# Attention in a graph and mixture-of-experts layer: values of four heads in 32-column tiles of TensorE, softmax denominators by a matmul of their own

**Profiler page.** The page is one execution under the profiler, slowest core; times in us unless marked ns, Lnnn a source line. Parts: engine busy times, 40 slices in busy tenths (PEclk is TensorE's granted clock), DMA queues, the critical chain, the costliest instruction groups (busy, mean ns, idle before and its releaser), DMA issues.

```text
span 1281.6 us, 15655 instructions
## 1 busy us (share of the span) xinstructions
PE 1152.0 (90%) x4984; PEld 622.1 (49%) x4985; DVE 766.3 (60%) x1388; ACT 476.1 (37%) x1028; POOL 399.0 (31%) x260
## 2 busy tenths in 40 slices
PE   6998878979899899999999999999999996988892
PEld 4543333434444444444444444444433244888881
DVE  8666985586747686766765675777305023444444
ACT  2200000000154444544545444544566651444440
POOL 8388872876301330122101120020002004343331
PEclk9999889989878999999999899999999997999986
DMA  5576756747301112111001001000000002111116
GB/s 206 209 270 259 252 183 207 264 144 272 121 2 37 52 35 107 38 35 25 23 14 36 13 18 44 1 18 1 1 1 16 3 1 62 56 55 54 55 45 209
DMA packets 45072, 110.22 MB, mean 86 GB/s; under 512 B 8853, under 2 KB 26301, under 8 KB 36541
## 3 DMA queue, kind: packets, MB, share of 16 engines
q1 hardware_dynamic: 39501, 98.21, 22.9%
q0 software_dynamic: 4352, 9.05, 2.1%
q10 hardware_dynamic: 1152, 2.10, 0.4%
HBM read 88.69 MB, written 12.22 MB: 79 GB/s over the span
## 4 chain that ended last, share of the span: by engine, by line
PE 64%; DVE 8%; issue 2%; ACT 2%; DMA 2%; POOL 1%; SPq 1%; POOLq 0%; DVEq 0%; ACTq 0%
PE ps L1283 20%; PE ps L1410 11%; PE ps L1306 11%; PE ps L1472 6%; PE ps L1491 4%; PE ps L1213 3%; DVE mx L1039 3%; PE ps L1483 2%; DMA kst<-result_rows 1%; POOL dispatched_rows L590 1%; PE ps L1316 1%; PE ps L1371 1%; PE ps L1454 1%; PE ps L1342 1%; PE ps L1351 1%
## 5 line engine op out<-in xcount | busy, mean ns | idle before, releaser
L1039 DVE TENSOR_REDUCE mx<-ps 128x1 f32<-128x512 f32 (+3 forms) x576 | 348.8, 641 | 167.6 <-PE ps L1306 133.6
L697 ACT ACTIVATE pb<-ps 128x512 f32<-128x512 f32 (+2 forms) x576 | 297.1, 560 | 312.1 <-PE ps L1410 240.6
L1283 PE MATMUL ps<-pb,v 128*64 128x512 f32 (+3 forms) x1152 | 297.4, 595 | 1.0 <-issue 0.9
L1306 PE MATMUL ps<-kst,qst 96*128 96x512 f32 (+3 forms) x576 | 257.6, 458 | 18.9 <-DVE mx L1039 10.9
L1213 PE MATMUL ps<-ring,gs 128*128 128x512 f32 x512 | 244.6, 617 | 8.5 <-DMA ring<-adj_t 5.6
L1410 PE MATMUL ps<-qst,kst 97*128 97x512 f32 (+2 forms) x576 | 237.0, 438 | 3.5 <-ACT pb L697 2.1
L571 POOL TENSOR_TENSOR acc_p<-acc_p,ring 128x1024 f32<-128x1024 f32 x80 | 200.2, 2502 | 25.6 <-DMA ring<-adj_t 17.6
L1306 PEld LDWEIGHTS ps<-kst,qst 96*128 96x128 f32 x576 | 111.3, 196 | 182.5 <-issue 131.2
L590 POOL DMA_INDIRECT dispatched_rows<-pay,slot x64 | 66.7, 1042 | 422.7 <-DVE slot L1097 405.6
L1410 PEld LDWEIGHTS ps<-qst,kst 97*128 97x128 f32 x576 | 109.1, 197 | 87.3 <-ACT pb L697 67.3
L1213 PEld LDWEIGHTS ps<-ring,gs 128*128 128x128 f32 x512 | 97.0, 197 | 108.5 <-issue 100.3
(11 more groups left out here) (195 smaller groups left out, 1147.4 us busy)
## 6 DMA issues: line engine op xcount, KB each, us to landing
ring<-adj_t SPq DMA_DIRECT2D x64, 1024.0 KB, 4.8
qst<-hl SPq DMA_DIRECT2D x96, 64.0 KB, 2.0
pb<-dispatched_rows SPq DMA_DIRECT2D x72, 66.0 KB, 1.9
kst<-result_rows SPq DMA_DIRECT2D x8, 512.0 KB, 7.6
kst<-hl SPq DMA_DIRECT2D x48, 64.0 KB, 2.0
w<-w_t SPq DMA_DIRECT2D x1, 2728.0 KB
cs<-cos_t SPq DMA_DIRECT2D x8, 256.0 KB, 3.6
cs<-sin_t SPq DMA_DIRECT2D x8, 256.0 KB, 4.4
```

The lines of the kernel that those rows point to most:

```text
L697: nc.scalar.activation(pb[:, u % PB, j, lo:CH], ps[:, (2 * u + j) % SB, lo:CH], ACT.Exp, scale=SCALE).then_inc(s_exp, 1)
L1039: nc.vector.reduce_max(mx[:, TPC * h + t, k:k + 1], bank[:, 0:w], X_AXIS).then_inc(free(o), 1)
L1283: last = nc.tensor.matmul(ps[2 * HD * j:2 * HD * j + 2 * HD, SB + pair, lo:CH], v1[:, st_, pair, :], pb[:, u % PB, j, lo:CH], start=(st_ = ...
L1306: last = nc.tensor.matmul(bank[:, 0:w], qst[0:STACK, c % QS, h, P * t:P * t + P], kst[0:STACK, h // 2, CH * k:CH * k + w], start=True, sto ...
```

**Starting point.**

| | before |
|---|---|
| median time of three runs | 1277.73 us (1277.14 to 1283.56) |
| span of the profiled execution | 1281.6 us |
| TensorE matmuls busy | 1152.0 us (90%), 4984 instructions |
| VectorE busy | 766.3 us (60%) |
| ScalarE busy | 476.1 us (37%) |
| GpSimd busy | 399.0 us (31%) |
| mean granted TensorE clock | 0.944 of full speed |
| values and denominators, 128x64 stationary | 1152 instructions, 297.4 us |
| scores, and scores for the maxima | 576 instructions, 237.0 us, and 576, 257.6 us |
| dispatch of rows by GpSimd | 64 instructions, 66.7 us, mean 1042 ns |
| 900 to 1000 us, the last chunk: TensorE, VectorE, ScalarE busy | 95.45, 29.22, 60.45 us |
| 700 to 800 us: TensorE, VectorE, ScalarE busy | 96.88, 66.49, 47.13 us |

**Computes.**

```python
# stage 1: aggregation over a 4096x4096 matrix
h = adj @ (features @ neigh_W.T) / (adj.sum(axis=1, keepdims=True) + 1.0)
x = x + concatenate([features, h], axis=-1) @ lin_W.T       # features = layernorm(x)
# stage 2: attention, on h = rmsnorm(u) * ln1_w, with u = layernorm(x)
q, k, v = rope(h @ wq.T), rope(h @ wk.T), h @ wv.T          # 4, 2, 2 heads of 32
scores = einsum('bhtd,bhsd->bhts', q, k) / sqrt(32)
scores = where(causal, scores, -1e30)
y = einsum('bhts,bhsd->bhtd', softmax(scores), v)
u = u + y @ wo.T
# stage 3: 8 experts, each row goes to its best 2
probs = softmax(flat @ router_w.T); tp, ti = top_k(probs, 2); tp = tp / sum(tp)
out = out + weights[:, e] * ((silu(flat @ w1[e].T) * (flat @ w3[e].T)) @ w2[e].T)   # every e
return x + u + out
```

**Patch.** Scores, exponentials and values go by pairs of key tiles: all 8 score matmuls of two key tiles (4 heads each), then the 8 value matmuls of the pair before, then the 8 denominator matmuls of the pair before that. `v1` holds the 32 value columns only; the values of the four heads go to the four 32-partition parts of one PSUM bank, and the denominators, a matmul with a 32-column stationary of ones for each head and key tile, to the same parts of a second bank. `DIRECT` names every pair of every chunk, so the GpSimd addition of two key tiles' probabilities, which the new code also has, is issued nowhere. The output now stands in PSUM as `wo` needs it; VectorE takes reciprocals of the whole 128x512 bank in four parts and multiplies once, and the transposes `to0`, `to1` and `ty` are gone. `pb` grows from 4x2 to 6x4 tiles of 512. To make room, the residual `xs` is stored to DRAM, the expert weights take its place later than before, and `xs` comes back as `x1b` in the expert stage, where VectorE adds `us` to it in eight parts instead of one instruction ahead of the experts. GpSimd issues its dispatches two behind each pair, not eight at once. The diff, cut to its core:

```diff
-WARM_TAIL = {"to0": 4, "ty": 6, "wo": 4, "ft": 20, "rt": 2, "cu": 22, "experts": 46}
+WARM_TAIL = {"wo": 22, "ft": 20, "rt": 2, "cu": 22, "experts": 46}
 X_PARTS = [(0, 1), (1, 4), (4, 8)]
-SPREAD = [54, 54, 51, 54, 54, 54, 54, 53]
-BEGIN = [0, 8, 8, 8, 8, 6, 8, 0]
-GAP = [0, 1, 1, 3, 2, 2, 2, 0]
-LATER = [0, 20, 20, 12, 20, 20, 20, 0]
+SPREAD = [54, 54, 54, 56, 57, 58, 58, 56]
+PROJ_AT, PROJ_GAP = 2, 2
+AFTER_SHARE = 0.6
...
-PB = 4
+PB = 6
+DIRECT = {c: tuple(range(2 * (c + 1))) for c in range(NCH)}
+DISPATCHES = 2
...
-        v1 = sb("v1", [P, TILES, NKV, 2 * HD])
+        v1 = sb("v1", [P, TILES, NKV, HD])
+        one32 = sb("one32", [P, HD])
...
-        pb = sb("pb", [P, PB, 2, CH])
+        pb = sb("pb", [P, PB, NH, CH])
         ta, tb = rec[:, 0, :], rec[:, 1, :]
         yT = sb("yT", [P, CH])
-        od = sb("od", [P, 2, CH])
-        rd = sb("rd", [P, 2, TPC, 2])
+        od = sb("od", [P, CH])
+        rd = sb("rd", [P, CH])
         pay = sb("pay", [P, 2, TPC, ROW])
         sqa = sb("sqa", [P, TPC, C])
-        yn = sqa[:, :, :].rearrange("p t (h d) -> p t h d", d=HD)
...
+        x1b = carve(TILES, C)
...
-        AFTER = ("to0", "to1", "ty", "wo", "sum", "ft", "rt", "rx", "cu")
-        BOTH = ("to0", "to1", "qa", "qb", "ty", "v", "wo", "sum", "kk", "ft", "rt", "rx", "cu")
+        DIVIDE = ("r0", "r1", "r2", "r3", "yd")
+        AFTER = DIVIDE + ("wo", "sum", "ft", "rt", "rx", "cu")
+        PROJECT = ("qa", "qb", "v", "kk")
...
-            thin = [(k, c - 1) for k in AFTER]
+            if c + 1 >= NCH:
+                return [("weights", e) for e in range(NE)]
+            among = scores(c + 1)
             if c + 2 < NCH:
-                thin = [(k, c + 2 if k in project else c - 1) for k in BOTH]
-            if c + 1 >= NCH:
-                return thin + [("weights", e) for e in range(NE)]
-            among = scores(c + 1)
-            for n, it in enumerate(thin):
-                found_at = BEGIN[c] + (GAP[c] + 1) * n + (LATER[c] if it[0] == "cu" else 0)
-                among.insert(min(found_at, len(among)), it)
+                for n, k in enumerate(PROJECT):
+                    among.insert(PROJ_AT + (PROJ_GAP + 1) * n, (k, c + 2))
             return among + [("mt", c + 1)]
+        def after_at(c, slots):
+            begin = 2 * 2 * NH
+            end = max(slots * SPREAD[c] / 64, begin + 2 * NH + 6)
+            rest = len(AFTER) - len(DIVIDE) - 1
+            return ([begin + 1 + 2 * n for n in range(4)] + [begin + 2 * NH]
+                    + [int(begin + 2 * NH + 1 + (end - begin - 2 * NH - 1) * AFTER_SHARE * n / rest) for n in range(rest)]
+                    + [int(end)])
...
+        direct = {steps_before(c) // 2 + m for c in range(NCH) for m in DIRECT[c]}
+        def adds_before(m):
+            return sum(k not in direct for k in range(m))
+        waiting = []
+        def behind_pair(m):
+            out = []
+            if m - 1 >= 0:
+                out += [("values", 2 * m - 2), ("values", 2 * m - 1)]
+                if m - 1 not in direct:
+                    out.append(("add", m - 1))
+            if m - 2 >= 0:
+                out.append(("den", m - 2))
+            for _ in range(DISPATCHES):
+                if waiting:
+                    out.append(waiting.pop(0))
+            return out
         for c in range(NCH):
             its = items_of(c)
-            n_units = 2 * TPC * (c + 1)
-            sent = 0
-            steps = []
-            for n in range(n_units):
-                unit = (c, n // 2, n % 2)
-                steps.append([("score",) + unit + (0,)])
-                steps.append([("score",) + unit + (1,), ("unit",) + unit])
-                if last_unit:
-                    steps.append([("values",) + last_unit])
-                last_unit = unit
-            for n, some in enumerate(steps):
-                ORDER += some
-                upto = min(len(its), len(its) * (n + 1) * 64 // (len(steps) * SPREAD[c]))
-                ORDER += its[sent:upto]
-                sent = upto
-        ORDER.append(("values",) + last_unit)
+            n_pairs = 2 * (c + 1)
+            slots = 2 * NH * n_pairs
+            sent = filled = 0
+            turns = list(zip(after_at(c, slots), [(k, c - 1) for k in AFTER])) if c else []
+            for mm in range(n_pairs):
+                m = steps_before(c) // 2 + mm
+                for sn in (2 * m, 2 * m + 1):
+                    for h in range(NH):
+                        ORDER.append(("score", sn, h))
+                        filled += 1
+                        upto = min(len(its), len(its) * filled * 64 // (slots * SPREAD[c]))
+                        ORDER += its[sent:upto]
+                        sent = upto
+                        while turns and turns[0][0] <= filled:
+                            it = turns.pop(0)[1]
+                            ORDER.append(it)
+                            if it[0] == "cu":
+                                waiting += [("dispatch", it[1], n) for n in range(2 * TPC)]
+                ORDER += behind_pair(m)
+                if mm == 0 and c:
+                    ORDER.append(("evacuate", c - 1))
+        ORDER += waiting
+        ORDER += [("values", N_STEPS - 2), ("values", N_STEPS - 1), ("evacuate", NCH - 1)]
+        for m in (N_PAIRS - 2, N_PAIRS - 1):
+            if m == N_PAIRS - 1 and m not in direct:
+                ORDER.append(("add", m))
+            ORDER.append(("den", m))
         ORDER += [(k, NCH - 1) for k in AFTER]
+        ORDER += [("dispatch", NCH - 1, n) for n in range(2 * TPC)]
...
+        def first_column(s):
+            c = chunk_of(s)
+            return max(0, P * (s - steps_before(c) - TPC * c))
...
+                if c == 1:
+                    await_read(sp, ("nat", NCH - 1))
+                    sp.dma_start(x1_rows, xs[:, :, :]).then_inc(s_spill, 16)
...
-                if c == 2:
-                    await_read(sp, ("hrow", NCH - 1))
-                    sp.dma_start(w13[:, :, :], w13_t).then_inc(s_moe, 16)
                 if c + 2 == NCH - 1:
                     sp.wait_ge(s_item, ITEM[("kk", NCH - 1)] + 1)
+                    sp.wait_ge(s_spill, 16)
+                    sp.dma_start(w13[:, :, :], w13_t).then_inc(s_w13, 16)
...
+            sp.dma_start(x1b[:, :, :], x1_rows).then_inc(s_x1b, 16)
...
-                if kind != "cu":
-                    continue
-                pool.wait_ge(s_slot, c + 1)
-                pool.wait_ge(s_cp, c + 1)
-                for t in range(TPC):
-                    for r in range(2):
-                        pool.indirect_dma_start(
-                            out=x_rows[:, :],
-                            out_offset=bass.IndirectOffsetOnAxis(ap=slot[:, r, t:t + 1].bitcast(mybir.dt.uint32), axis=0),
-                            in_=pay[:, r, t, :], in_offset=None).then_inc(s_disp, 16)
...
-            u = 0
             for o in ORDER:
-                if o[0] == "unit":
-                    _, c, st_, pair = o
-                    if u >= PB:
-                        act.wait_ge(s_pv, u - PB + 1)
-                    lo = max(0, P * (st_ - TPC * c))
-                    for j in range(2):
-                        act.wait_ge(s_qk, 2 * u + j + 1)
-                        nc.scalar.activation(pb[:, u % PB, j, lo:CH], ps[:, (2 * u + j) % SB, lo:CH], ACT.Exp,
-                                             scale=SCALE).then_inc(s_exp, 1)
-                    u += 1
-                    if c and (st_, pair) == (0, 0):
-                        evacuate(c - 1)
-                elif o[0] == "to0" and o[1] == NCH - 1:
-                    evacuate(NCH - 1)
-                    nc.scalar.activation(warm[:, 0:1], eps6[:, :], ACT.Sqrt).then_inc(s_warm, 1)
+                if o[0] == "score":
+                    _, sn, h = o
+                    if sn >= PB:
+                        act.wait_ge(s_den, (sn - PB) // 2 + 1)
+                    lo = first_column(sn)
+                    n = NH * sn + h
+                    act.wait_ge(s_qk, n + 1)
+                    nc.scalar.activation(pb[:, sn % PB, h, lo:CH], ps[:, n % SB, lo:CH], ACT.Exp,
+                                         scale=SCALE).then_inc(s_exp, 1)
+                elif o[0] == "evacuate":
+                    c = o[1]
+                    act.wait_ge(s_pv, steps_before(c + 1))
+                    if c:
+                        act.wait_ge(s_yd, c)
+                    nc.scalar.copy(od[:, :], ps[:, SB, :]).then_inc(s_y, 1)
+                    if c == NCH - 1:
+                        nc.scalar.activation(warm[:, 0:1], eps6[:, :], ACT.Sqrt).then_inc(s_warm, 1)
...
+                if kind in DIVIDE[:4]:
+                    k = DIVIDE.index(kind)
+                    dve.wait_ge(s_den, steps_before(c + 1) // 2)
+                    if c:
+                        dve.wait_ge(s_yd, c)
+                    nc.vector.reciprocal(rd[:, P * k:P * k + P], ps[:, SB + 1, P * k:P * k + P]).then_inc(s_rd, 1)
```

(177 more changed lines are left out.)

43 lines of the change are left out of this document (21 added, 22 removed).

**After the run.** Run time went up by 5.7%.

| | before | after |
|---|---|---|
| median time | 1280.31 us (4 runs, 1277.14 to 1283.56) | 1353.49 us (4 runs, 1352.95 to 1354.76) |
| ratio, 95% interval | | 1.0566 (1.0536 to 1.0596) |
| span of the profiled execution | 1281.6 us | 1352.9 us |
| first exponential to last (attention) | 691.4 us | 762.5 us |
| of it at half clock, by the trace's clock records | 44.6 us | 187.7 us |

The change made the kernel 5.7% slower. The 71.3 us of the span lie in the attention, which grew by 71.1 us; nothing else moved by more than 1.4 us. By chunk it grew by 1.0, 5.4, 9.8, 15.7, 10.4, 8.0, 10.6 and 10.2 us, from the first to the last.

The account below looks back on a forecast made before the run. The prediction took TensorE to bound the attention and summed 1278 - 26 (fewer switches) - 13 (transposes) - 4 (dispatch) + 10 (last-chunk bursts) + 10 (earlier waits) + 1 (residual) = 1256 us, range 1228 to 1290.

Parts of the forecast that it names:

- TensorE bounds the attention: Attention: TensorE sets the pace, two key tiles costing 6.7 us, 4.04 of them for values.
- four matmuls of 32 columns run side by side: Value and denominator matmuls: 16 of 32 columns pass as four groups of at most 1.01 us, 4.04 us.
- the strongest way to slower: Attention: 32-column parts run two at a time, up to 4 us more per pair, about 1510 us; slower overall had 0.17.
- fewer switches between scores and values: Attention: 16 matmuls may take 3.6 us, not 4.04; worth 0 to 30 us over 72 pairs, taken as 26.
- The 10 us for bursts in the last chunk: Last chunk: scores in bursts of eight wait for 0.57 us exponentials over three banks, adding 10 us.
- the term of about 10 us for new waits in the earlier chunks: Earlier chunks: maxima of 0.66 us crowd into the bursts and reciprocals are added, about 10 us of new waits.
- the reciprocals add 3.35 us a chunk: VectorE: reciprocals add 3.35 us a chunk, counted within the about 10 us of new waits in earlier chunks.
- the last reciprocals take back what the last transposes gave: End of attention: the last reciprocals cost about what dropping the last transposes saves.
- the dispatch which took 5.16 us beside one long VectorE addition becomes short, 4 us: Dispatch that took 5.16 us during a long VectorE add: becomes short, saving 4 us.
- The 1 us for reloading the residual: Expert stage: reloading the residual may hold the experts up by 1 us.
- The 13 us for the transposes: Attention chunks: dropped transposes save 13 us, from 4.9 us in four chunks for one kind, about half for the turn back.

**Why the prediction was wrong.**

Main cause: the new order puts eight score matmuls in a row, without values between them. TensorE then runs ahead of ScalarE (0.57 us for an exponential, one every 0.49 us in a burst) and VectorE (0.64 us for a maximum), waits for one of their three banks each, and the granted clock falls to its lower level in such stretches, for 187.7 us of the attention where it was 44.6. With the eight scores kept in a row and the old 64-column matmuls put back the kernel took 1355.7 us, as the changed one with 1353.5; with the 32-column matmuls kept and a group of four behind every second score it took 1294.9 us, against 1280.3 before. The prediction was 1256 us.

- That TensorE bounds the attention was right, and it is why the clock counts. TensorE is busy for 661 of 691 us before.
- That four matmuls of 32 columns run side by side, as two of 64 do, was right. Sixteen float32 matmuls of 32 columns take 3.57 us (1064.59 to 1068.16 after the change), and eight of 64 columns take 3.58 us in the same order. So the strongest way to slower that the prediction named, parts running two at a time, with 1510 us, didn't occur. The Trainium skill, "TensorEngine Tiling (Array Packing)", section "When to Use Tiling", gives a 32-column stationary four-way column tiling; the trace agrees, four such matmuls passing in the 0.99 us that two of 64 columns take with 1.01.
- That fewer switches between scores and values bring the 16 matmuls of two key tiles to 3.6 us, 26 us in all, was right in the 3.6 us, but only inside the burst. Within it four matmuls pass in two halves of 0.43 us (a float32 matmul is two instructions), and only the last half before the scores takes longer, about 0.56 us (3.57 less seven times 0.43). Woven among scores a group takes 0.99 us, as two of 64 columns did with 1.01. No run had this gain without the burst that costs more. The Trainium skill, "TensorEngine Tiling (Array Packing)", section "Key Properties", says that changing the tiling mode drains TensorE; the 0.1 us or so that is lost at each way out fits that, though no run isolates it.
- The 10 us for bursts in the last chunk, where scores wait for exponentials, were right in kind, too small in size. At full clock eight scores take 3.63 us instead of 2.68 (four times 0.67), over 16 pairs 15 us. The cheaper matmuls give back 0.47 us a pair, so that a pair takes 7.20 us instead of 6.7 at full clock. The chunk as a whole grew by 10.2 us, of which the lower clock has a part (20.5 us at half clock, 3.4 before); that this is near 10 is luck.
- The step that failed is the term of about 10 us for new waits in the earlier chunks, where the maxima crowd into the same bursts and the reciprocals come on top. These seven chunks grew by 61 us together, from 578 to 639 us. With a group of matmuls behind every second score instead of the bursts they took 595 us, so the order accounts for 44 of the 61. TensorE's idle time ahead of the maxima's score matmuls doubled (18.9 to 39.1 us), its idle time in the whole attention rose by 39.8 us, where bursts in the last chunk and waits in the earlier ones had been given 10 each, and its busy time by 31.3 us where the sum expected a fall.
- With it fails what the sum left at nothing without a reason: the clock was no term at all. Half clock in the attention rose from 44.6 to 187.7 us, 126 of these 143 us in the earlier chunks; where TensorE is the bound, 143 us more of it can cost up to 72 us. With one small bf16 matmul filled in before each score, and nothing taken away, it fell to 78.6 us and the kernel to 1326.1 us: 27 us back in spite of 576 more matmuls. How the other 46 us divide between waiting and clock stays open, since the two come together and the filler itself took time. The Trainium skill, "TensorE: Matmul & The Clock Gate", section "A second HAM failure mode: psum-queue depth-cycling", tells of the same for another kernel, TensorE pausing briefly and often between groups as it goes round its PSUM banks, with the clock going up and down. This trace agrees: in the last chunk each of five scores in a burst waits for its bank, the weight load standing idle for 0.30 us each time, and the clock falls there.
- That the reciprocals add 3.35 us a chunk was right in size (four of 0.94 us), and their cost was taken too low. With a group of matmuls behind every second score, cutting the reciprocals to 2 columns made the kernel 11.1 us faster: there they alone cost what was allowed for all new waits of the earlier chunks. At most 0.8 us of this is the last chunk's tail, where the way from the first reciprocal to the output projection went from 4.27 to 3.45 us.
- That the last reciprocals take back what the last transposes gave was about right: from the first reciprocal to the output projection the changed kernel takes 4.26 us (1116.55 to 1120.81), where the first transpose stood 3.42 us ahead of it (1040.64 to 1044.06). Yet the tail from the last exponential to the output projection went from 4.5 us (1039.56 to 1044.06) to 10.1 us (1110.70 to 1120.81). The other 4.8 us are values and denominators of the last two pairs, which the new order leaves behind the last exponential: the reciprocals start 5.85 us after it, the transposes started 1.08 us after it. This is moved work, not new work. The rows of that tail after the change:

```profile
1110.25 1.71 PE L1345 MATMUL ps<-pb,v 128*32 128x512 f32 x16
...
1114.14 2.34 PE L1364 MATMUL ps<-pb,one 128*32 128x512 f32 x32
...
1116.55 3.39 DVE L1090 RECIPROCAL rd<-ps 128x128 f32<-128x128 f32 x4 [20.16 <-PE ps L1364]
1119.97 0.69 DVE L1095 TENSOR_TENSOR yT<-od,rd 128x512 f32<-128x512 f32 x1
...
1120.81 1.13 PE L1421 MATMUL ps<-wos,yT 128*128 128x128 f32 x8 [0.65 <-DVE yT L1095]
```

- That the dispatch which took 5.16 us beside one long VectorE addition becomes short, 4 us, was right. In the changed kernel the dispatches behind the last chunk take 0.96 us each, eight of them 10.0 us where they had taken 14.2, and this gives back most of the 5.6 us of the tail: from the last exponential to the experts 1.4 us are lost in all.
- The 1 us for reloading the residual: nothing was lost, the experts took 202.5 us and had taken 203.7.
- The 13 us for the transposes: they are gone, but no run shows the gain alone. The kernel with groups woven in and nearly no reciprocals, which has neither transposes nor bursts, takes 1283.8 us, the same as before the change; it has 79.3 us at half clock in the attention, not 44.6.

**What to carry to other kernels.**

A new order of the same matmuls can cost several per cent of the time by itself. Between two blocks that feed different engines, count for each block alone, not for their sum, whether the slowest reader of its PSUM banks keeps up: here eight scores of 0.33 us faced exponentials that follow each other every 0.49 us over three banks, and the maxima among them took 0.64 us each. Where TensorE is the bound, look at its granted clock beside its busy time, and weave the work that waits for nobody among the work that waits.

**What the runs showed of the hardware that had not been expected.**

- The granted clock fell in stretches of short waits where TensorE looks busy: by the modelled ends TensorE is busy for 91% of the attention after the change (96% before), and still the time at half clock is four times as long. In the chunk with 16 key tiles 92% busy went with a mean clock of 0.83, and 96% with 1.00 before.
- Useless work can make a kernel faster: 576 added matmuls took the changed kernel from 1353.5 to 1326.1 us.
- Four float32 matmuls of 32 columns, into four partition ranges of one PSUM bank, take as long as two of 64 columns: 0.99 and 1.01 us between scores, and 3.57 and 3.58 us for sixteen and eight in a row. Splitting values and denominators cost TensorE nothing.
